# The first image of a four-stage convolution block: shorter VectorE operations, another order at its end, other loads and a second queue for its halos

### What does this kernel compute?

```python
x = x + _L0_conv_ref(_gn(x), w_qkv, w_proj, b_proj, rel_pos_h, rel_pos_w)   # window attention
x = x + _L1_conv_ref(_gn(x), w1)                                            # 3x3 conv, 16 -> 16
x = x + _L2_conv_ref(_gn(x), W, b)                                          # 4x4 grid of 3x3 conv cells + relu
x = x + _L3_conv_ref(_gn(x), w_int8, scale_weight, bias)                    # quantised 3x3 conv
```

```python
attn = q[:, None] * k[None, :]                  # 16 x 16
attn = softmax(attn + (rel_h + rel_w), axis=-1)
out  = attn @ v                                 # then a 16x16 projection over channels, + b_proj
```

### What does the change do?

- x comes in a second copy `xa`, laid out by the host as XA is; each load of x is one DMA.
- `g_all` has a semaphore of its own, so TensorE's first norm matmuls wait for it alone; VectorE's first statistics wait for x alone. The other ten constants are waited for after the first norm. There the sum of the two bias halves is also made in a transposed copy, `first_rel`, which image 0 reads.
- ScalarE runs a small Exp as its first instruction.
- The maximum over the 16 keys becomes four `tensor_tensor` maxima of 8, 4, 2 and 1 rows of 112.
- On TensorE, in the last iteration den(6) comes before num(5); then num(5), num(6), proj(5), proj(6).
- On VectorE, three of the four statistics of XB stand before the last residual. Image 0's norm for conv1 runs by itself, then `normalise_stream`, and only then image 1's statistics, norm and first chunk.
- Image 0's two halos are split: SyncE sends the lower half and one seam, ScalarE the upper half and the other seam.

The diff, cut to its core:

```diff
+        def send_side(eng, key, at):
+            T, s = S[key[1]], halo[key]
+            eng.dma_start(T[at + 32:at + 48, 1:HG], T[at + 16:at + 32, 0:HG - 1]).then_inc(s, 16)
+            eng.dma_start(T[at + 48:at + 64, 0:HG - 1], T[at:at + 16, 1:HG]).then_inc(s, 16)
+
+        def send_seam(eng, key, way):
+            T, s = S[key[1]], halo[key]
+            if way == 0:
+                eng.dma_start(T[96:112, 0], T[16:32, HG - 1]).then_inc(s, 16)
+            else:
+                eng.dma_start(T[48:64, HG - 1], T[64:80, 0]).then_inc(s, 16)
...
@@ block.sync, load_x
-                for h in range(2):
-                    for g in range(NQ):
-                        at = 64 * h + 16 * g
-                        sp.dma_start(XA[at:at + 16].rearrange("p (y w) -> p y w", w=XW),
-                                     x[i][:, BROWS * g:BROWS * (g + 1), XW * h:XW * (h + 1)]).then_inc(x_in, 16)
+                sp.dma_start(XA[:], xa[i]).then_inc(x_in, 16)
@@ send_input
-                send_half(sp, INPUT)
+                if isinstance(i, int) and i == 0:
+                    send_side(sp, INPUT, 0)
+                    send_seam(sp, INPUT, 0)
+                else:
+                    send_half(sp, INPUT)
@@ block.scalar
-ACT_FIRST = {0: [("qkv", 0, 0), ("exp", 0, 0), ("qkv", 1, 0), ("exp", 1, 0)], 3: [("exp", 2, 0)],
+ACT_FIRST = {0: [("qkv", 0, 0), ("exp", 0, 0), ("halo", 1, 0), ("qkv", 1, 0), ("exp", 1, 0)], 3: [("exp", 2, 0)],
...
+            def first_halo(which):
+
+                act.wait_ge(c_ready, (which + 1) * NQ)
+                send_side(act, INPUT, 64)
+                send_seam(act, INPUT, 1)
...
+            act.wait_ge(half_set, 1)
+            nc.scalar.activation(warm[:], minus_half[:], ACT.Exp).then_inc(warmed, 1)
             act.wait_ge(consts_in, N_CONST * 16)
...
             act.wait_ge(zeroed, N_ZERO)
+            first_halo(0)
             body(-1)
@@ block.tensor
+            pe.wait_ge(ga_in, 16)
             side_step(-2, "mean0", 0)
             side_step(-2, "var0", 0)
+            pe.wait_ge(consts_in, N_CONST * 16)
...
             for k in range(WROWS):
-                if k >= 1:
+                if 1 <= k < WROWS - 1:
                     first_num(k - 1)
...
+            first_num(WROWS - 2)
+            first_num(WROWS - 1)
             side_step(-2, "proj", WROWS - 2)
-            first_num(WROWS - 1)
             side_step(-2, "proj", WROWS - 1)
@@ block.vector, first_scores
-                    rel = relb[:].rearrange("p (a b) -> p b a", b=WPX).unsqueeze(2).to_broadcast(shape)
+                    rel = first_rel.rearrange("p (b a) -> p b a", b=WPX).unsqueeze(2).to_broadcast(shape)
...
+                    first.inc(nc.vector.tensor_tensor(first_max, e[:, 0:8], e[:, 8:16], ALU.max))
+                    first.wait()
+                    for n in (4, 2):
+                        first.inc(nc.vector.tensor_tensor(first_max[:, 0:n], first_max[:, 0:n], first_max[:, n:2 * n],
+                                                          ALU.max))
+                        first.wait()
                     dve.wait_ge(scores_ready, j)
-                    first.inc(nc.vector.tensor_reduce(mx[:], e.rearrange("p b n -> p n b"), AX.X, ALU.max))
+                    first.inc(nc.vector.tensor_tensor(mx[:], first_max[:, 0], first_max[:, 1], ALU.max))
@@ first_attention
                 norm(0, 0, first, mv0, nm0[:, 3:4], nm0)
+                dve.wait_ge(consts_in, N_CONST * 16)
+                flip = "p (a b) -> p b a"
+                nc.vector.tensor_tensor(first_rel.rearrange("p (b a) -> p b a", b=WPX), relb[:].rearrange(flip, b=WPX),
+                                        relw.rearrange(flip, b=WPX), ALU.add).then_inc(relb_ready, 1)
+                dve.wait_ge(relb_ready, 1)
+                nc.vector.tensor_tensor(relb[:], relb[:], relw, ALU.add).then_inc(relb_ready, 1)
+                dve.wait_ge(relb_ready, 2)
...
+                first_divide(WROWS - 1)
                 residual(0, WROWS - 2)
-                first_divide(WROWS - 1)
-                turn(0, first, None, True)
+                xb = XB[:].rearrange("p g w -> p (g w)")
+                dve.wait_ge(x1_ready, WROWS - 1)
+                for c in range(NQ - 1):
+                    first.inc(nc.vector.bn_stats(st1[:, c, :], xb[:, c * QN:(c + 1) * QN]))
+                residual(0, WROWS - 1)
+                dve.wait_ge(x1_ready, WROWS)
+                first.inc(nc.vector.bn_stats(st1[:, NQ - 1, :], xb[:, (NQ - 1) * QN:]))
+                first.hold()
+                nc.vector.bn_aggr(mv1[:], st1[:].rearrange("p c k -> p (c k)")
+                                  ).then_inc(norm_sems[1]["meanvar_ready"], 1)
+                norm(0, 1, first, mv1, dev1[:], nm1)
+                normalise_stream(1, nm1, 0)
+                dve.wait_ge(x_in, 2 * 16)
+                block_stats(0, XA[:], st0, mv0, first)
+                norm(1, 0, first, mv0, nm0[:, 3:4], nm0)
+                normalise_chunk(1, 0)
```

More of the change, by code:

```diff
@@ L252, with conv_block @@
 W_ALL = _n
-def conv_block(nc, x, xs, wqkv, wproj, bproj, rel_bias, w1, wc, bc, w3, sw3, b3, g_all, ident, out):
+def conv_block(nc, xa, xs, wqkv, wproj, bproj, rel_bias, w1, wc, bc, w3, sw3, b3, g_all, ident, out):
     ctx = ExitStack()
@@ L310, in conv_block @@
         dev1 = sb("deviation1", [BP, 1])
+        warm = sb("warm", [128, B])
         ext = sb("extremes", [128, 2, B])
@@ L335, in conv_block @@
         first_den = spare[0][0:BP, 2 * E_LEN + 2 * CHUNK:2 * E_LEN + 3 * CHUNK]
+        first_rel = spare[0][0:BP, 2 * E_LEN + 3 * CHUNK:2 * E_LEN + 3 * CHUNK + WPX * WPX]
+        at_max = 2 * E_LEN + 3 * CHUNK + WPX * WPX
+        first_max = spare[0][0:BP, at_max:at_max + E_LEN // 2].rearrange("p (b n) -> p b n", b=WPX // 2)
         def first_E(j):
@@ L358, in conv_block @@
         consts_in = sem("consts_in")
+        ga_in = sem("ga_in")
         zeroed = sem("zeroed")
         half_set = sem("half_set")
+        warmed = sem("warmed")
         relb_ready = sem("relb_ready")
@@ L456, in send_half @@
             for at in (0, 64):
-                eng.dma_start(T[at + 32:at + 48, 1:HG], T[at + 16:at + 32, 0:HG - 1]).then_inc(s, 16)
-                eng.dma_start(T[at + 48:at + 64, 0:HG - 1], T[at:at + 16, 1:HG]).then_inc(s, 16)
-            eng.dma_start(T[96:112, 0], T[16:32, HG - 1]).then_inc(s, 16)
-            eng.dma_start(T[48:64, HG - 1], T[64:80, 0]).then_inc(s, 16)
+                send_side(eng, key, at)
+            send_seam(eng, key, 0)
+            send_seam(eng, key, 1)
         block = ctx.enter_context(nc.Block())
@@ L532, in _ @@
             load_x(0)
-            for dst, src in ((ga[:], g_all), (wq_sb[:], wqkv), (relb[:], rel_bias[0].partition_broadcast(BP)),
+            sp.dma_start(ga[:], g_all).then_inc(ga_in, 16)
+            for dst, src in ((wq_sb[:], wqkv), (relb[:], rel_bias[0].partition_broadcast(BP)),
                              (relw, rel_bias[1].partition_broadcast(BP)), (wp_sb[:], wproj),
@@ L647, in _ @@
         def _(act):
+            def first_halo(which):
+                act.wait_ge(c_ready, (which + 1) * NQ)
+                send_side(act, INPUT, 64)
+                send_seam(act, INPUT, 1)
             def side_step(m, kind, k):
                 i = m + 2
-                if kind == "qkv":
+                if kind == "halo":
+                    first_halo(k)
+                elif kind == "qkv":
                     act.wait_ge(qkv_done, i * WROWS + k + 1)
@@ L845, in body @@
                     seen = cell
-            pe.wait_ge(consts_in, N_CONST * 16)
             def first_sums(kind, k, done_sem):
@@ L1125, in first_attention @@
                 first.start(0)
-                dve.wait_ge(x_in, N_LOAD * 16)
+                dve.wait_ge(x_in, 16)
                 block_stats(0, XA[:], st0, mv0, first)
                 norm(0, 0, first, mv0, nm0[:, 3:4], nm0)
+                dve.wait_ge(consts_in, N_CONST * 16)
[5 more added lines that the diff above has]
+                dve.wait_ge(relb_ready, 2)
                 first_normalise(0)
@@ L1151, in turn @@
                 if more:
-                    dve.wait_ge(x_in, (i + 2) * N_LOAD * 16)
+                    dve.wait_ge(x_in, (i + 2) * 16)
                     block_stats(0, XA[:], st0, mv0, ch)
@@ L1253, in body @@
                     side.end()
-            dve.wait_ge(consts_in, N_CONST * 16)
-            nc.vector.tensor_tensor(relb[:], relb[:], relw, ALU.add).then_inc(relb_ready, 1)
-            dve.wait_ge(relb_ready, 1)
             first_attention()
@@ L1315, in _ @@
                 nc.vector.tensor_tensor(xc, conv_ps[:, s % 4, 0:4 * W], xc, ALU.add).then_inc(summed, 1)
-N_CONST = 11
-N_LOAD = 2 * NQ
+N_CONST = 10
 N_ZERO = 5 * ROWS + 3 * 3
@@ L1325, with _blocks @@
 MAIN_CHAIN = NQ + 3
+def _blocks(x):
+    return np.ascontiguousarray(x.reshape(B, CH, NQ, BROWS, 2, XW).transpose(0, 4, 2, 1, 3, 5)).reshape(
+        B, BP, BROWS * XW)
 def _streams(x):
```

(2 more changed lines are left out.)

### What did one profiled run look like?

The page is one execution under the profiler, slowest core; times in us unless marked ns, Lnnn a source line. Parts: engine busy times, 40 slices in busy tenths (PEclk is TensorE's granted clock), DMA queues, the critical chain, the costliest instruction groups (busy, mean ns, idle before and its releaser), DMA issues.

```text
span 3228.1 us, 86901 instructions
## 1 busy us (share of the span) xinstructions
PE 2784.7 (86%) x39132; PEld 1176.4 (36%) x39132; DVE 2328.3 (72%) x2057; ACT 2011.5 (62%) x2317; POOL 23.2 (1%) x67
## 2 busy tenths in 40 slices
PE   3654799989999899989998999989998989899934
PEld 2552333333333333333333333333333333333312
DVE  7978994989788995899598977899688940410324
ACT  1103976767767676766766775767777666667414
POOL 0000000000000000000000000000000000000000
PEclk8876899999999999999999999999999999999977
DMA  2103666577756766576647775676757556866566
GB/s 61 10 1 51 86 77 86 76 92 101 89 85 87 106 77 94 72 109 82 87 72 94 104 89 80 88 105 81 102 76 107 72 71 81 102 91 82 72 125 121
DMA packets 81495, 269.69 MB, mean 84 GB/s; under 512 B 64592, under 2 KB 65360, under 8 KB 69200
## 3 DMA queue, kind: packets, MB, share of 16 engines
q1 hardware_dynamic: 81104, 263.86, 60.0%
HBM read 23.01 MB, written 12.85 MB: 11 GB/s over the span
## 4 chain that ended last, share of the span: by engine, by line
PE 67%; DVE 14%; ACT 8%; issue 7%; SPq 1%; DMA 1%; POOL 0%; DVEq 0%; POOLq 0%; ACTq 0%
PE conv_banks L817 42%; PE conv_banks L831 19%; ACT pair L676 4%; ACT half L676 3%; DVE half L1009 2%; PE side_banks L778 2%; DVE pair L1009 1%; DVE score_max L1098 1%; PE stat_bank L788 1%; ACT scores L662 1%; PE conv_banks L906 1%; PE side_banks L744 1%; DVE pair L1095 1%; PE conv_banks L852 1%; DVE scores L1024 1%
## 5 line engine op out<-in xcount | busy, mean ns | idle before, releaser
L817 PE MATMUL conv_banks<-pair,w_cells 128*32 128x392 f32 x17664 | 1542.3, 498 | 43.6 <-issue 30.3
L676 ACT ACTIVATE pair<-conv_banks,b_cells 32x784 f32<-32x784 f32 x1316 | 1212.9, 922 | 566.9 <-PE conv_banks L831 500.2
L831 PE MATMUL conv_banks<-half,w_cells 64*32 64x392 f32 x18432 | 876.6, 507 | 141.7 <-ACT pair L676 61.4
L817 PEld LDWEIGHTS conv_banks<-pair,w_cells 128*32 128x32 f32 x17664 | 551.0, 109 | 978.8 <-issue 926.4
L676 ACT ACTIVATE half<-conv_banks,b_cells 32x392 f32<-32x392 f32 (+1 forms) x780 | 520.3, 667 | 198.3 <-PE conv_banks L831 126.6
L831 PEld LDWEIGHTS conv_banks<-half,w_cells 64*32 64x32 f32 x18432 | 336.8, 107 | 661.9 <-issue 614.4
L1009 DVE TENSOR_SCALAR half<-conv_banks,b_cells 32x392 f32<-32x392 f32 (+1 forms) x180 | 114.4, 636 | 326.5 <-PE conv_banks L831 168.3
L1009 DVE TENSOR_SCALAR pair<-conv_banks,b_cells 32x784 f32<-32x784 f32 x220 | 227.5, 1034 | 108.2 <-PE conv_banks L831 98.1
L1022 DVE TENSOR_TENSOR scores<-qkv 128x1792 f32<-128x1792 f32 x98 | 198.0, 2020 | 93.4 <-ACT qkv L657 93.2
L662 ACT ACTIVATE scores<-scores 128x1792 f32<-128x1792 f32 x104 | 176.7, 1699 | 100.7 <-DVE scores L1100 57.4
L1032 DVE TENSOR_REDUCE score_max<-scores 128x112 f32<-128x1792 f32 x98 | 198.0, 2020 | 9.5
(11 more groups left out here) (95 smaller groups left out, 1095.2 us busy)
## 6 DMA issues: line engine op xcount, KB each, us to landing
pair<-pair SPq DMA_DIRECT2D x384, 391.9 KB, 8.6
half<-half SPq DMA_DIRECT2D x352, 192.4 KB, 5.4
x_block<-in_x SPq DMA_DIRECT2D x64, 98.0 KB, 5.5
stream<-in_xs SPq DMA_DIRECT2D x8, 784.0 KB, 9.1
x_scratch<-stream SPq DMA_DIRECT2D x8, 784.0 KB, 7.5
pair<-x_scratch SPq DMA_DIRECT2D x8, 784.0 KB, 16.0
out_dram<-pair SPq DMA_DIRECT2D x32, 196.0 KB, 4.3
half<-half SPq DMA_DIRECT2D x176, 7.1 KB, 4.6
```

The source lines that it names most:

```text
L676: done = nc.scalar.activation(dst, src, ACT.Relu, bias=b_ap)
L817: done = nc.tensor.matmul(conv_ps[32 * q:32 * q + 32, n + b, 0:QN], w, P[row][:, QG * s + BG * (q // 2):QG * s + BG * (q // 2 + 1), BX * ( ...
L831: done = nc.tensor.matmul(conv_ps[32 * q:32 * q + 32, n + h, 0:QN], w_all[rows, at:at + 32], T[rows, QG * u + BG * (q // 2):QG * u + BG * ...
```

### How long did it take before?

| | |
|---|---|
| runs of the kernel before | 3226.65, 3230.14, 3231.54 us (median 3230.14) |
| profiled execution | 3229.92 us, span 3228.1 us |
| mean granted clock of TensorE | 0.952 |
| busy, share of the span | PE 86%, PEld 36%, DVE 72%, ACT 62%, POOL 1% |
| DVE, busy tenths in slices of 81 us | 7978994989788995899598977899688940410324 |
| PE, same slices | 3654799989999899989998999989998989899934 |
| DMA | 269.69 MB, 81495 packets, 64592 of them under 512 B |

### What was expected?

VectorE's chain before the loop was taken as the bound: 44.55 us gained up to normalise_stream's end, 6.1 lost behind it, 2.65 gained at the halo; 3229.9 - 41.1 = 3188.8, so 3189 us, range 3182 to 3197.

### What happened to the run time?

Change in run time: -1.2%.

The changed kernel runs in 3190.1 us as the median of four runs (3185.8 to 3192.0), the kernel before in 3228.9 on the same chip (3226.7 to 3231.5). The ratio is 0.9878, 95% interval 0.9861 to 0.9895. The forecast was 3189, between 3182 and 3197. The profiled execution took 3190.66 us against 3229.92, 39.3 less; the medians are 38.8 apart, and 41.1 had been forecast.

What follows compares the result with a forecast made beforehand.

Steps and rivals of the forecast that it cites:

- Loads, constants and table load: Kernel start: x in one load, constants hidden, first normalise 8.0 us sooner; dummy Exp hides the table load, 1.3 us.
- Bias and maximum: Image 0's attention, fourteen halves: add 3.19 to 2.02 us, maximum 0.64 us less; 25.3 us gained in all.
- Rival (c): Bias add gets no faster, its cost being the three-dimensional pattern, not the step; 16.4 us less gain, 3205; chance 0.06.
- Last denominators first: End of image 0's attention: den(6) fills the idle before num(5), so the aggregate starts at 235.2 instead of 242.27; gain 7.0.
- Norm chain alone: Image 0's norm for conv1: 2.95 us gained to normalise; deferred image 1 work loses 4.65, conv1's cold second half 1.5.
- Two halo queues: Second halo before cell (0, 0): issue-bound, so splitting issues saves 2.75 us, limited to 2.65 by exp(1).
- under 6 us behind the second stream: Sign of being right: cell (0, 0) starts this soon after the second normalise_stream, near 249.
- Rival (b): At the halos, the two queues share the transfer time and give nothing: 3191.7 us; chance 0.14.
- The cover named for it: At cell (0, 0), ScalarE's first empty would meet exp(1), held by VectorE until 291.57, limiting the halo gain to 2.65 us.
- The loop's loads: x as one DMA in the loop: TensorE waits for banks, so gain taken as 0, between 0 and 7.3 us.
- Rival (e): The loop's x loads cost after all and TensorE's 7.3 us wait goes: 3182 us; chance 0.07.
- Rivals (d), (f) and (g): Constants land late, 3192, 0.07; lead lost in the loop, within 0.2%, 0.02; TensorE's attention clock stays low, 3240, 0.03.

Runs made afterwards that it cites:

- the last version: Changed kernel with one halo queue, image 1's early work in idle gaps, divide(4) before weigh(5), image 0's lower-half halo copies sent early: 3175.9 us.
- image 1 in the gaps: Changed kernel with one halo queue, image 1's statistics and norm chain moved into idle gaps, its first chunk ahead of the stream: 3186.4 us.
- chains together: Changed kernel with one halo queue, image 0's norm for conv1 and image 1's attention norm interleaved again: 3184.6 us.

### Why was the prediction right, and where it was not?

The frame held: VectorE's chain before the loop, the loop moved as a whole. The lead at cell (0, 0) was forecast as 41.2 us and is 41.5; the execution gained 39.3, within what two traces of one kernel differ by. But that 41.5 comes so close is in part luck: the steps ahead of the halo gained 3.1 us more than forecast, and the halo 2.75 less.

1. **Loads, constants and table load (8.0 and 1.3): right**, 7.94 and 1.34. The constants were hidden, as worked out. Taking the dummy Exp out costs 1.35 at the mark.
2. **Bias and maximum (25.3): right in mechanism, 1.3 too small.** Measured 26.6, of which the strided bias is 16.6 and the reduce 10.2 when undone. The bias was forecast at 16.4, the maximum at 9.0. The term that was mis-sized is in the main the old maximum: 3.15 is the row of the first half chunk, and the fourteen take 44.8 us in the trace before, 3.20 each, which is 0.7 more in all; the old adds, 44.9 us, are 0.2 more. Rival (c) is refuted: with the same pattern the add takes 3.18 at a step of 16 and 2.02 without it.
3. **Last denominators first (7.0): right, 1.3 too small.** From the last weighing but one to the aggregate it was 40.28 us and is 31.94, 8.3 less. den(6) behind its cold projection took 9.4 us (172.58 to 181.96), not 10.24: the granted clock was 0.73 from 176 to 178, 3.4 us behind the projection's start, where in the row I took it was 0.50 until 233 and 0.76 from there to 235, 5.3 us behind it. The two num sums took 12.1, not 12.5. Of the 8.3 the order alone is 6.8 when undone.
4. **Norm chain alone (2.95 gained, 6.1 lost): the two terms were right, and their sum says what the forecast did not say aloud: this part of the change is a loss.** Measured 3.5 gained, 4.4 lost at add_conv1, 1.6 lost to conv1's cold second half (granted clock 0.56). Undone, cell (0, 0) comes about 3 us earlier.
5. **Two halo queues (2.65): wrong.** The step that failed is "TensorE starts 3.2 us after the last issue, so it looks issue-bound", and with it the sign of "under 6 us behind the second stream": it was 8.72. The issues themselves are slow because the transfers hold them: half the bytes shortened them and brought the landing 4 us forward. Rival (b), at 0.14, is what happened in this step. The rule of the Trainium skill quoted there (DMA: Bandwidth & Descriptors, "Rules for kernel authors") was the better guide: with it the term is 0, as measured (8.70 us with one queue, 8.72 with two). Rows that could have told it apart were in the trace before: the third and the fourth issue on SyncE take 1.06 and 1.14 us, where the first two, copies of the same size, take 0.51 and 0.59.
6. **The cover named for it held:** with a faster halo the first empty stops at exp(1), 2.65 sooner (half the bytes, and the last version).
7. **The loop's loads (0): right.** Rival (e) is refuted: undoing it changes nothing, and the wait of 7.3 us did not go. The loop's period was to stay unchanged: from one write of x_scratch to the next, the seven intervals take 342.8 us on average before and 343.0 after. But the first of them is 1.7 us longer, more than the 1 us named as a sign of being wrong; the traces of unedited loops differ by as much, as said below. **Rivals (d), (f) and (g)** did not occur: the constants were in time, the lead survived, and the clock came back within the attention.

So before the halo the chain was 3.1 us ahead of the forecast (end of the second stream at 239.78 instead of 242.9), and the missing 2.75 of the halo took it back.

What stays open is why one kernel's traces differ by up to 4 us in the loop. The writes of x_scratch show where they do: the interval from the second to the third takes 351.4 us in the kernel before, 351.1 in the changed kernel, 353.1 in its second trace, and 354.4 to 355.0 in five versions (half the bytes, the strided bias, and the three further versions from image 1 in the gaps on), so those traces gave 3 to 4 us of their lead back there. With it goes TensorE's clock: in the round that begins at 1047.18 in the changed kernel the granted clock falls to 0.50 once, some 185 us in; in the last version's, which begins at 1034.42, it stays at 0.5 for longer there and falls twice more, near 300 and 335 us in (0.66 and 0.68 over 5 us). TensorE is busy there for 331.0 us instead of 326.8, with the same 4822 matmuls. Why the clock falls there in one trace and not in the next, no run shows.

### What carries over to other kernels?

Before moving a wait behind another engine's queue, ask whether the issue is slow or is held up by the transfer: equal issues that grow longer were the sign of a full pipe here, and what shortened it was fewer bytes after the wait (send what is ready early), not a second queue. A chain that is run alone is only faster if the work put behind it isn't awaited on the same engine; find an idle gap for that work instead. And read a change's parts one by one at a mark in the trace: a sum that comes out right can hide a part that costs and a part that does nothing.

### What did the hardware show that was not expected?

- An operand read at a step of 16 floats makes a 1792-element add 3.2 instead of 2.02 us. A maximum over the same elements takes 3.15 to 3.22 at a step of 224 floats and 2.02 over neighbours (the loop's own, at 220.24 in the changed kernel). Operands with steps of 0 and restarts every 16 elements cost nothing: 2.02.
- Halving the bytes of four 192 KB copies within SBUF, with the number of packets unchanged (192 with the seams), brought the matmul that waits for them from 8.7 to 4.7 us behind the first issue, and the issues on ScalarE from 1.69 and 2.04 to 0.86 and 0.61 us.
- Whether a 4 us burst of matmuls at 1.2 GHz is followed by 2.4 GHz differed with what came before it. It was in the kernel before and with chains together, with 5.7 and 5.6 us of idle ahead of the burst behind another product's matmuls. It was not (granted clock 0.50 to 0.53) with 12.7, 12.8 and 9.9 us of idle ahead. Five cases, and no rule is drawn from them.
